# Softmax reciprocals in PSUM, weight rounding over four steps, and a layernorm between the keys' copies

## The diff under test

Three things change, all in VectorE's program. The reciprocals of the softmax sums go to 16 free columns of PSUM bank 0 in place of an SBUF tile, and the division is a tensor_tensor in place of a scalar_tensor_tensor with a scalar of 1. The four operations that round the ffn weights, which stood together in step 1, stand one each in steps 2, 4, 6 and 8. In odd steps the copies of the keys are cut in two, and the second layernorm (with its maximum) stands between the parity copies and the high and low parts.

```diff
-        inv_sum = sb("inv_sum", [ROWS, HEADS])
...
+        def inverse_sums(n):
+
+            return bank[0][0:n, 448:448 + HEADS]
...
-            def split_keys(g, pair):
+            def parity_keys(g):
 
                 dve.wait_ge(k_done, groups(g + 2))
                 wait(dve, scores_done, 2 * g)
-                wait(dve, shifted_done, 2 * g - 4)
-                src = both_halves(bank[2])
                 for e in range(2):
-                    ins = dve.tensor_scalar(k_parity[:, :, :, e, :].rearrange("p g c t -> p c g t"), src,
+                    ins = dve.tensor_scalar(k_parity[:, :, :, e, :].rearrange("p g c t -> p c g t"), both_halves(bank[2]),
                                             parity_sb[:, e:e + 1], None, ALU.mult)
                 ins.then_inc(k_parity_ready, 2)
-                dve.tensor_copy(k_high[pair][:, :, :, :], src).then_inc(k_high_ready, 2)
+
+            def split_keys(g, pair):
+
+                wait(dve, shifted_done, 2 * g - 4)
+                dve.tensor_copy(k_high[pair][:, :, :, :], both_halves(bank[2])).then_inc(k_high_ready, 2)
                 dve.wait_ge(k_high_ready, groups(g + 2))
-                dve.tensor_tensor(k_low[pair][:, :, :, :], src, k_high[pair][:, :, :, :].bitcast(F32), ALU.subtract).then_inc(k_copied, 2)
+                dve.tensor_tensor(k_low[pair][:, :, :, :], both_halves(bank[2]), k_high[pair][:, :, :, :].bitcast(F32),
+                                  ALU.subtract).then_inc(k_copied, 2)
...
-                dve.reciprocal(inv_sum[0:n, :], weighted[0:n, :, HEAD:VW].rearrange("p h d -> p (h d)")).then_inc(sum_inverted, 1)
+                dve.reciprocal(inverse_sums(n), weighted[0:n, :, HEAD:VW].rearrange("p h d -> p (h d)")).then_inc(sum_inverted, 1)
...
-                dve.scalar_tensor_tensor(out=attn[0:n, :, :], in0=weighted[0:n, :, 0:HEAD], scalar=1.0,
-                                         in1=inv_sum[0:n, :].rearrange("p (h o) -> p h o", o=1).to_broadcast([n, HEADS, HEAD]),
-                                         op0=ALU.mult, op1=ALU.mult).then_inc(attn_ready, 1)
+                dve.tensor_tensor(attn[0:n, :, :], weighted[0:n, :, 0:HEAD],
+                                  inverse_sums(n).rearrange("p (h o) -> p h o", o=1).to_broadcast([n, HEADS, HEAD]),
+                                  ALU.mult).then_inc(attn_ready, 1)
...
                     if runs(i, 1):
-                        split_keys(i + 1, (q + 1) % 4 // 2)
+                        parity_keys(i + 1)
                     if runs(i, -2):
                         second_layernorm(i - 2)
+                    if runs(i, 1):
+                        split_keys(i + 1, (q + 1) % 4 // 2)
...
-            def quantize_weights():
+            def weight_exponents():
                 dve.wait_ge(w_step, 2)
                 fp8_exponent(w_magic[:, :], w_t[:, :], w_step)
+
+            def weight_magic():
                 dve.wait_ge(w_step, 3)
                 fp8_magic(w_magic[:, :], w_step)
+
+            def weight_sums():
                 dve.wait_ge(w_step, 4)
                 dve.tensor_tensor(w_sum[:, :], w_t[:, :], w_magic[:, :], ALU.add).then_inc(w_step, 1)
+
+            def round_weights():
                 dve.wait_ge(w_step, 5)
                 dve.tensor_tensor(w_fp8[:, :, :].rearrange("p c d -> p (c d)"), w_sum[:, :], w_magic[:, :],
                                   ALU.subtract).then_inc(w_ready, 1)
...
-            inside = {0: scale_weights, 1: quantize_weights}
+            inside = {0: scale_weights, 2: weight_exponents, 4: weight_magic, 6: weight_sums, 8: round_weights}
```

## What the kernel has to compute

```python
h = patches @ W.T + b + pos                                # 64 x 36 x 256
h = concat([cls_tok, h], axis=1)                           # 64 x 37 x 256
n = layernorm(h)
k, q, v = [heads(n @ w.T) * 256**-0.5 for w in (W_key, W_query, W_value)]
s = where(causal, q @ k.T * 16**-0.5, -inf)
h = h + (softmax(s) @ v) @ W_proj * 256**-0.5
n = layernorm(h)
w_fp8, w_scale = quant_fp8(weight)                         # scale = 448 / max|w|, rounded to e4m3
x_fp8, x_scale = quant_fp8(n)                              # the maximum runs over all of n
h = h + bf16((x_fp8 @ w_fp8.T) * (x_scale * w_scale) + bias)
```

## Baseline

| what | value |
|---|---|
| median of 3 runs | 343.43 us (342.71 to 345.56) |
| profiled execution, its own time | 340.66 us |
| profiled execution, its span | 338.9 us |
| PE / DVE / ACT / POOL busy | 87% / 79% / 51% / 64% |
| PE busy, DVE busy, granted clock, 45 to 60 us | 10.99 us, 14.70 us, 0.86 |
| the same, 60 to 84.4 us | 23.89 us, 18.84 us, 0.94 |
| the same, 158 to 182 us | 23.11 us, 20.48 us, 1.00 |
| the same, 296 to 339 us (pass two) | 18.76 us, 37.08 us, 0.50 |

### One profiled run, no edit

How to read it: one execution, slowest core, us unless ns; L and a number is a source line. 1 busy time by engine, 2 the same in 40 slices (tenths; PEclk the granted TensorE clock), 3 DMA queues, 4 the chain that set the end, 5 groups by cost and what they waited for, 6 DMA issues and landing times. The chain is left out here.

```text
span 338.9 us, 7962 instructions
## 1 busy us (share of the span) xinstructions
PE 294.4 (87%) x3050; PEld 238.4 (70%) x3050; DVE 266.1 (79%) x573; ACT 173.0 (51%) x287; POOL 216.2 (64%) x276
## 2 busy tenths in 40 slices
PE   6899995999999999899999999999999999535552
PEld 3768784878788779788787887798898777323331
DVE  2656589489789799797897897996886766679995
ACT  4368571555763774575566647735733743034420
POOL 4546944577867967966787679678574565235551
PEclk9899797799999999999999999997996999955555
DMA  7720020020020020110200200200000000001114
GB/s 245 218 62 26 16 69 2 0 82 2 2 81 4 0 82 3 40 44 2 82 0 2 82 3 2 81 2 2 0 4 2 0 2 2 0 2 55 55 54 125
DMA packets 7887, 13.03 MB, mean 38 GB/s; under 512 B 1309, under 2 KB 4138, under 8 KB 7850
## 3 DMA queue, kind: packets, MB, share of 16 engines
q1 hardware_dynamic: 7850, 12.53, 12.6%
HBM read 10.10 MB, written 2.42 MB: 37 GB/s over the span
## 5 line engine op out<-in xcount | busy, mean ns | idle before, releaser
L859 POOL TENSOR_TENSOR probs_low<-probs,probs_high 111x888 f16<-111x888 f32 (+1 forms) x44 | 80.2, 1841 | 14.2 <-ACT probs_high L689 14.2
L986 DVE TENSOR_REDUCE row_max<-scores 111x8 f32<-111x888 f32 (+1 forms) x44 | 45.3, 1047 | 7.2 <-PE scores L507 7.2
L820 POOL TENSOR_TENSOR var_eps<-mean_var,eps_col 111x1 f32<-111x1 f32 (+1 forms) x44 | 8.9, 202 | 61.8 <-DVE mean_var L1000 37.3
L689 ACT ACTIVATE probs<-scores 111x888 f32<-111x888 f32 (+1 forms) x44 | 39.6, 899 | 11.3 <-PE scores L474 11.3
L689 ACT ACTIVATE probs_high<-scores 111x888 f16<-111x888 f32 (+1 forms) x44 | 39.6, 901 | 0.0
L361 PE MATMUL bank<-w_tok_high,x_high 128*111 128x256 f32 (+1 forms) x120 | 36.1, 301 | 0.6 <-DVE h L946 0.5
L361 PE MATMUL bank<-w_tok_low,x_high 128*111 128x256 f32 (+1 forms) x120 | 34.6, 288 | 0.0
L361 PE MATMUL bank<-w_tok_high,x_low 128*111 128x256 f32 (+1 forms) x120 | 34.4, 286 | 0.0
L1019 DVE TENSOR_REDUCE weighted<-bank 111x68 f32<-111x204 f32 (+1 forms) x88 | 27.4, 362 | 8.0 <-PE bank L398 8.0
L837 POOL TENSOR_TENSOR x_low<-x_sb,x_high 128x666 fp32r<-128x666 f32 (+1 forms) x20 | 31.4, 1574 | 2.8 <-ACT x_high L624 2.8
L676 ACT ACTIVATE attn_high<-bank 128x222 fp32r<-128x222 f32 (+1 forms) x22 | 7.7, 350 | 41.8 <-PE bank L445 41.7
(11 more groups left out here) (142 smaller groups left out, 867.1 us busy)
## 6 DMA issues: line engine op xcount, KB each, us to landing
x_sb<-x_groups SPq DMA_DIRECT2D x22, 333.0 KB, 2.9
out<-h SPq DMA_DIRECT2D x10, 192.0 KB
w_tok_sb<-w_tok SPq DMA_DIRECT2D x2, 384.0 KB, 4.3
out<-h SPq DMA_DIRECT2D x10, 30.0 KB
w_k_sb<-w_k SPq DMA_DIRECT2D x1, 256.0 KB, 7.8
w_q_sb<-w_q SPq DMA_DIRECT2D x1, 256.0 KB, 7.9
w_v_sb<-w_v SPq DMA_DIRECT2D x1, 256.0 KB, 8.2
w_ffn_sb<-w_ffn SPq DMA_DIRECT2D x1, 256.0 KB, 7.4
```

Of the source, the lines that this page charges most:

```text
L689: ins = act.activation(dst[:, :, 0:n].rearrange("p (j s) t -> p j s t", j=2), scores[b][0:n, :, 0:4 * ROWS].rearrange("p j (s t) -> p j s ...
L859: pool.tensor_tensor(slots_of(probs_low, b, n), probs[0:n, part, 0:n], slots_of(probs_high, b, n), ALU.subtract).then_inc(probs_low_ready, 1)
L986: dve.tensor_reduce(row_max[0:n, b * 8:(b + 1) * 8].rearrange("p (j s) -> p j s", j=2), scores[b][0:n, :, 0:4 * ROWS].rearrange("p j (s t) ...
```

## A guess before measuring

TensorE was taken to set the pace in the steady stage, with VectorE making it wait once per odd step. 5.5 + 3.2 + 1.0 - 1.5 = 8.2 us, from 343.4 to 335.2 us, range 329.5 to 340.5.

## On the chip

New time over old: 0.9592, so faster.

| what | before | after |
|---|---|---|
| median | 344.5 us (342.71 to 345.96, 4 runs) | 329.58 us (329.53 to 332.69, 4 runs) |
| ratio of the times | | 0.9592, 95% interval 0.9514 to 0.9669 |
| profiled execution, its own time | 340.66 us | 329.55 us |
| profiled execution, its span | 338.9 us | 327.7 us |

The kernel is about 14 us faster (4.1% by the ratio; the medians differ by 14.9 us). A ratio leaves out executions more than 1.5% above the fastest of the same kernel, so it can differ from that of the medians. The two profiled executions lie 11.1 us apart, because the profiled one of before is a quick one of its kind. What the traces explain in detail is therefore those 11.1 us.

A forecast was written before the change was run, and what follows sets the result against it.

The forecast's parts named there:

- the stop: Behind the four weight-rounding operations on VectorE, TensorE waits 3.2 us for the rest of the values; claimed to go, 3.2 us.
- the division: Odd steps: reciprocals in PSUM cut it from 1.57 to about 0.42 us; TensorE regains about 0.67 us each, 5.5 us.
- The clock: Granted clock of 0.86 around the hole at the weights' rounding should partly rise: 1 us more gained.
- The pieces: Four weight-rounding operations in even steps, 0.7 us alone, 1.5 to 2.1 us beside GpSimd: 1.5 us back in all.
- The layernorm: Between the keys' copies, before GpSimd's long subtraction: falls from 1.41 to about 0.42 us, gain 0.
- The way to a slower kernel: Weight pieces collide with GpSimd's subtraction, delaying attention sums and maxima 2 us each, 8 us: 347 us; slower by over 1% 0.03.

## Review

### Why the prediction held in its direction and was too small

The forecast was 335.2 us, 8.2 us less than before. The measured time is 329.58 us, about 14 us less. That is 0.08 us inside the fast end of the range of 329.5 to 340.5, and that it came to lie inside is partly luck: the main term was far too small. The direction was right, and so were the mechanisms of the stop and of the division; the order of the causes was not.

**The main cause is the spread of the weights' rounding.** Moving the four rounding operations apart, and nothing else, brought the time from 343.2 to 332.9 us, and putting them back together in the changed kernel raised it from 329.6 to 341.2 us (336.7 us by the ratio to the kernel before). The forecast gave this part 2.7 us net: 3.2 us for TensorE's stop, 1 us for the clock, less 1.5 us for what the four pieces would cost in their new places. The stop, in which TensorE waited for the rest of the values behind the four operations, was sized right: 3.2 us, and it went. The other two terms were mis-sized:

- The clock. Behind the stop TensorE ran at half of its 2.4 GHz for 6.8 us in three of the four traces of kernels that have the stop, and for 3.4 us in the fourth; the four traces without the stop have the full clock from 48 to 64 us. TensorE was busy for 6.71 of the 7.5 us behind the stop, at a clock of 0.54, so the stretch cost up to 3.45 us (0.46 x 7.5) and not 1. It could have been worked out beforehand: the clock between 56 and 64 us was 0.58 in the trace before, and the forecast used a wider window, which blurred it.
- The pieces. They were said to cost 1.5 us and cost nothing that the trace shows. They take 0.42, 0.42, 0.68 and 0.68 us, 2.19 us in all against 7.1 us when they stood together, since they run before GpSimd's long subtraction and fit in idle time of VectorE.

That makes 6.7 us of about 10, and the traces bear it out: with the weights spread alone, the stretch from the first to the fourth division took 35.2 us in place of 41.8. The profiled execution of the kernel before was 2.5 us quicker than its median, so most of the remaining 3 us is in no trace. In the executions behind the medians the kernels with the stop lose 35.3 to 37.7 us of clock on average and those without it 28.2 to 32.0 us, some 7 us less, of which the stretch behind the stop is 3.45. The rest is half clock elsewhere. Between 64 and 285 us the single traces have between one and seven stretches of 3.4 us and do not tell why the stop should bring more; this stays open.

**The division.** The forecast said that with the reciprocals in PSUM the division would fall from 1.57 to 0.42 us in odd steps, and that TensorE would get back 5.5 us of waits. The mechanism was right: the division took 0.39 to 0.42 us for all 22 groups, and with the reciprocals back in SBUF and the instruction unchanged it took 1.55 us again beside GpSimd's copy. With this change alone the kernel took 338.3 us, a gain of 4.9 us (4.2 by the ratio), close to the term. Beside the spread weights the medians give 2.5 to 2.6 us (332.9 to 330.4, 332.2 to 329.6 us), less than the spread of the executions of each kernel. Two things can make it smaller there. The collision needs GpSimd's copy to begin before the division, by 0.34 us in the usual case; with the weights spread some odd steps had the division begin 0.08 us first and take 0.42 us with nothing changed in it, and TensorE's waits for it were 3.6 us and not 4.3. The other is half clock. From 80 to 212 us TensorE's idle time fell from 4.61 to 1.18 us between the traces before and after, and the clock fell from 1.00 to 0.96, 5.3 us. All four traces with the reciprocals in PSUM have three stretches of 3.4 us there, and those with them in SBUF none, except the one with the layernorm moved alone, which has four. That the missing wait brings them is not shown. The order can be the other way round: where a stretch stood ahead of a division in that exception, it made TensorE late, and the collision and the wait went because of it. Averaged over all executions, the lost clock is higher with the reciprocals in PSUM in three of four pairs of kernels and lower in one.

The forecast also called the waits for the division "10.7 us in all, 16 times". The same seven stops stand in two rows, at the weight loads and at the matmuls, and TensorE's waits were 6.4 us by one (with two more stops) and 4.3 us by the other. The term mostly escaped the error, as it took 0.67 us for one stop and counted eight to nine odd steps: six of the seven stops were 0.67 to 0.68 us and the seventh 0.28.

**The layernorm.** The forecast was a faster subtraction, 1.41 to 0.42 us, and no gain. The subtraction did so (0.41 us). Alone the new order took 342.5 us against 343.2 us, and with the old order put back the changed kernel took 330.4 against 329.6 us, both inside the spread of the executions. The ratio of the first, 0.9929 (0.9877 to 0.998), is a gain of 2.4 us (0.7 to 4.2), so a small gain is not shut out.

**The way to a slower kernel** was that the weights' pieces collide with GpSimd's long subtraction and delay the maxima by 2 us each. None did: each ended 0.26 to 0.27 us before that subtraction began.

A port stands behind the slow division: the Trainium skill, SBUF — State Buffer, section "SBUF: two separate sides", says that VectorE and GpSimd share a pair of SBUF ports as an exclusive lock. A GpSimd operation that reads SBUF and a VectorE operation with two SBUF inputs exclude each other there, as do GpSimd and a VectorE operation in a two-port mode, and whoever starts first holds the pair for the whole instruction. The traces agree for the division in both orders, though the operation that came second lost less than the overlap (1.15 of 1.29 us, and 0.18 of 0.34 us): a division begun 0.34 us after GpSimd's copy ended 0.28 us behind it, and one begun 0.08 us before it took 0.42 us while the copy took 1.80 us in place of 1.62. A division with the reciprocals in PSUM, begun 0.33 us after the copy, took 0.39 us.

### What to carry to other kernels

Before a piece of work is called off the path, look at what it holds up in the one step where it stands, and read the granted clock in a narrow window right behind the stop: half the length of the half-clock stretch behind it belongs to the price of the stop, here up to as much again as the stop itself (3.45 and 3.2 us). Short VectorE operations on SBUF cost two to five times as much beside a long GpSimd operation as ahead of it (0.68 and 1.50 us, 0.42 and 2.11 us), so place them in the gap before it; for the two-input division, an operand in PSUM did the same. A wait that an engine loses can come back in another form: compare idle time and clock over the same stretch, and count one stop once.

### What the runs showed of the hardware that was not expected

- TensorE went to half clock (1.2 of 2.4 GHz) for about 3.4 us in the middle of work, with no long stop in front: in the kernel with the new division alone the clock was 1.00 with 3.81 of 4.00 us busy, then 0.50 with 3.40 of 3.40 us busy, then 1.00 again. Such a stretch costs up to 1.7 us, half its length (an estimate).
- The lost clock changes from one execution of a kernel to the next. Three executions of the changed kernel took 329.5 to 329.6 us at a mean clock of 0.911, the fourth 332.7 us at 0.901: 3.1 us more time, and 3.6 us more of lost clock.
- A slower clock can cure a collision: in the kernel with the layernorm moved alone a division right after a stretch of half clock began 1.73 us after GpSimd's copy, which had finished by then, and took 0.40 us; in a step without one it began 0.34 us after the copy and took 1.57 us.
